# The last two batches of an attention and expert kernel: post-processing in pairs of tiles on two PSUM banks, and one router moved into the main beat

## The edit

For the last two batches (6 and 7) the tiles' `post` starts at slots 11, 12, 19 and 20 in place of 11, 18, 25 and 32. Odd tiles use a second bank, half of `psp`, which the projections don't need any more, and a tile waits for the tile two before it to leave its bank. The router of batch 6 runs its steps 0 to 10 in slots 29 to 39 of the last main beat, and step 11 in slot 0 of the first drain beat; it was in slots 0 to 11 of that drain beat. The router of batch 7 moves in the same way, from the second drain beat to slots 29 to 39 of the first, between the last scatters of batch 6. The scatters of batch 6 and of batch 7 start from slot 1 of their beats (12 before).

```diff
--- before.py
+++ after.py
@@ -196,6 +196,7 @@
             PRE_AT, PRE_EVERY, PRE_PARTS = 2, 9, 11
             POST_AT, POST_EVERY, POST_PARTS = 11, 7, 8
             SCATTER_AT = 12
+            LAST_POST, LAST_ROUTE, ROUTE_PARTS = (0, 1, 8, 9), 29, 12
 
             FIRST_EVERY = 5
 
@@ -204,6 +205,12 @@
 
                 first = isinstance(h, int) and h * 2 + par == 0
                 return (ps1 if first and t % 2 else psp), (2 if first and t else 1)
+
+            def post_bank(h, par, t):
+
+
+                last = isinstance(h, int) and h * 2 + par >= BATCH - 2
+                return (psp[:, 0] if t % 2 else psq[:]) if last else psq[:], last
 
             def beat(steps, h, par, pre=True, main=True, behind=True, late=True):
                 nxt = (h, 1) if par == 0 else (h + 1, 0)
@@ -213,10 +220,16 @@
 
                     ago = [((h, par, p - n) if main else None) if p >= n else
                            ((*prv, PAIRS_OF_HEADS + p - n) if behind else None) for n in (1, 2)]
-                    if late and slot < SCATTER_AT:
+                    if behind and not pre and slot >= LAST_ROUTE:
+                        steps["route"](*prv, slot - LAST_ROUTE)
+                    routed = late and not main
+                    if routed and slot == 0:
+                        steps["route"](h - 1, par, ROUTE_PARTS - 1)
+                    if late and not routed and slot < ROUTE_PARTS:
                         steps["route"](h - 1, par, slot)
+                    first = 1 if routed else SCATTER_AT
                     for n in range(TILES * TOP):
-                        if late and slot == SCATTER_AT + n * (SLOTS - SCATTER_AT) // (TILES * TOP):
+                        if late and slot == first + n * (SLOTS - first) // (TILES * TOP):
                             steps["scatter"](h - 1, par, n)
                     for t in reversed(range(TILES)):
                         k = slot - PRE_AT - PRE_EVERY * t
@@ -224,7 +237,7 @@
                             steps["pre"](*nxt, t, k)
                     steps["main"]((h, par, p) if main else None, *ago, s)
                     for t in reversed(range(TILES)):
-                        k = slot - POST_AT - POST_EVERY * t
+                        k = slot - POST_AT - (POST_EVERY * t if pre else LAST_POST[t])
                         if behind and -1 <= k < POST_PARTS:
                             steps["post"](*prv, t, k)
                     steps["products"](*ago, s)
@@ -547,36 +560,37 @@
                 def post(h, par, t, k):
                     b = h * 2 + par
                     tile, u = b * TILES + t, t % 2
+                    at, two_banks = post_bank(h, par, t)
                     if k == 0:
                         if isinstance(b, int) and tile == 0:
                             pe.wait_ge(s_late, 48)
                         pe.wait_ge(s_oT, 4 * (b + 1))
-                        pe.wait_ge(s_pre, held(tile))
+                        pe.wait_ge(s_pre, held(tile - 1 if two_banks and t else tile))
                         if t == 0:
                             pe.wait_ge(s_pl, held(b * 4))
                         for g in range(KV_HEADS):
-                            last = pe.transpose(psq[:, g * P:(g + 1) * P], oT[par][:, g, t * P:(t + 1) * P], ident)
+                            last = pe.transpose(at[:, g * P:(g + 1) * P], oT[par][:, g, t * P:(t + 1) * P], ident)
                         last.then_inc(s_o_ps, 1)
                     if k == 1:
                         pe.wait_ge(s_y, tile + 1)
                         for c in range(KC):
-                            last = pe.transpose(psq[:, c * P:(c + 1) * P], yb[u][:, c * P:(c + 1) * P], ident)
+                            last = pe.transpose(at[:, c * P:(c + 1) * P], yb[u][:, c * P:(c + 1) * P], ident)
                         last.then_inc(s_yT_ps, 1)
                     if k == 2:
                         pe.wait_ge(s_yT, tile + 1)
                         for c in range(KC):
-                            last = pe.matmul(psq[:, 0:D], yT[u][:, c, :], wo_s[:, c, :],
+                            last = pe.matmul(at[:, 0:D], yT[u][:, c, :], wo_s[:, c, :],
                                              start=(c == 0), stop=(c == KC - 1))
                         last.then_inc(s_att_ps, 1)
                     if k == 5:
                         pe.wait_ge(s_x2n, tile + 1)
                         for c in range(KC):
-                            last = pe.transpose(psq[:, c * P:(c + 1) * P], pay[par][:, t, c * P:(c + 1) * P], ident)
+                            last = pe.transpose(at[:, c * P:(c + 1) * P], pay[par][:, t, c * P:(c + 1) * P], ident)
                         last.then_inc(s_x2T_ps, 1)
                     if k == 6:
                         pe.wait_ge(s_x2T, tile + 1)
                         for c in range(KC):
-                            last = pe.matmul(psq[:, 0:EXPERTS + SHARED], x2T[u][:, c, :], wroute_s[:, c, :],
+                            last = pe.matmul(at[:, 0:EXPERTS + SHARED], x2T[u][:, c, :], wroute_s[:, c, :],
                                              start=(c == 0), stop=(c == KC - 1))
                         last.then_inc(s_pre_ps, 1)
 
@@ -693,6 +707,7 @@
 
                 def post(h, par, t, k):
                     tile, u = (h * 2 + par) * TILES + t, t % 2
+                    at, _ = post_bank(h, par, t)
                     if t == 0 and k == -1:
                         take_o(h, par, KV_HEADS - 1)
                     if k in (0, 3) and isinstance(h, int) and h * 2 + par == BATCH - 1:
@@ -707,15 +722,15 @@
                                       wgu[:, part * width:(part + 1) * width]).then_inc(e_w, 16)
                     if k == 1:
                         act.wait_ge(s_yT_ps, tile + 1)
-                        act.copy(yT[u][:], psq[:, 0:D].rearrange("p (k n) -> p k n", k=KC)).then_inc(s_yT, 1)
+                        act.copy(yT[u][:], at[:, 0:D].rearrange("p (k n) -> p k n", k=KC)).then_inc(s_yT, 1)
                     if k == 5:
                         act.wait_ge(s_x2T_ps, tile + 1)
-                        act.copy(x2T[u][:], psq[:, 0:D].rearrange("p (k n) -> p k n", k=KC)).then_inc(s_x2T, 1)
+                        act.copy(x2T[u][:], at[:, 0:D].rearrange("p (k n) -> p k n", k=KC)).then_inc(s_x2T, 1)
                     if k == 6:
                         act.wait_ge(s_pre_ps, tile + 1)
-                        act.copy(logit[par][:, t, :], psq[:, 0:EXPERTS])
+                        act.copy(logit[par][:, t, :], at[:, 0:EXPERTS])
                         act.wait_ge(s_x2out[u], held(16 * ((h * 2 + par) * 2 + t // 2)))
-                        act.copy(x2[u][:, D:D + SHARED], psq[:, EXPERTS:EXPERTS + SHARED]).then_inc(s_pre, 1)
+                        act.copy(x2[u][:, D:D + SHARED], at[:, EXPERTS:EXPERTS + SHARED]).then_inc(s_pre, 1)
 
                 def route(h, par, k):
                     b = h * 2 + par
@@ -813,9 +828,10 @@
                 def post(h, par, t, k):
                     b = h * 2 + par
                     tile, u = b * TILES + t, t % 2
+                    at, _ = post_bank(h, par, t)
                     if k == 0:
                         dve.wait_ge(s_o_ps, tile + 1)
-                        heads = psq[:].rearrange("p (n d) -> p n d", d=32)
+                        heads = at.rearrange("p (n d) -> p n d", d=32)
                         dve.reciprocal(rden[u][:], heads[:, :, HEAD_D]).then_inc(s_rden, 1)
                         dve.wait_ge(s_rden, tile + 1)
                         dve.wait_ge(s_yT_ps, held(tile - 1))
@@ -826,7 +842,7 @@
                         dve.wait_ge(s_att_ps, tile + 1)
                         dve.wait_ge(s_xb, tile + 1)
                         dve.wait_ge(s_x2out[u], held(16 * (b * 2 + t // 2)))
-                        dve.tensor_tensor(x2[u][:, 0:D], psq[:, 0:D], xb[u][:], ALU.add).then_inc(s_x2, 1)
+                        dve.tensor_tensor(x2[u][:, 0:D], at[:, 0:D], xb[u][:], ALU.add).then_inc(s_x2, 1)
                         dve.wait_ge(s_x2, tile + 1)
                         dve.bn_stats(stat2[u][:], x2[u][:, 0:D]).then_inc(s_stat2, 1)
                         dve.wait_ge(s_stat2, tile + 1)
```

## The program it belongs to

```python
x = x + attn(layernorm(x))          # q, k, v, rope, causal softmax, y @ Wo.T + bo
h = layernorm(x)
logits = h @ gate_w.T               # 64 experts
topv, topi = jax.lax.top_k(logits, 8)
rw = softmax(topv)
W = zeros((N, 64)).at[arange(N)[:, None], topi].set(rw)
gate, up = split(einsum('nh,eih->nei', h, gu_w))
out = einsum('nei,ehi->nh', silu(gate) * up * W[:, :, None], dp_w)
out = out + sigmoid(h @ sh_gate1_w.T) * ((silu(h @ sh_gate_w.T) * (h @ sh_up_w.T)) @ sh_down_w.T)
x = x + out
```

## The kernel as it stood

| | |
|---|---|
| time, median of 3 runs | 1307.79 us (1305.2 to 1310.47) |
| the profiled execution | 1309.67 us, its span 1307.9 us |
| TensorE busy | 1099.2 us (84%) |
| VectorE busy | 712.5 us (54%) |
| ScalarE busy | 679.4 us (52%) |
| GpSimd busy | 730.4 us (56%) |
| scatters of the first stage | 256, 1006 ns each |

### One profiled run, no edit

How to read it: one execution, slowest core, us unless ns; L and a number is a source line. 1 busy time by engine, 2 the same in 40 slices (tenths; PEclk the granted TensorE clock), 3 DMA queues, 4 the chain that set the end, 5 groups by cost and what they waited for, 6 DMA issues and landing times. The chain is left out here.

```text
span 1307.9 us, 26903 instructions
## 1 busy us (share of the span) xinstructions
PE 1099.2 (84%) x7746; PEld 834.8 (64%) x7746; DVE 712.5 (54%) x2210; ACT 679.4 (52%) x1650; POOL 730.4 (56%) x978
## 2 busy tenths in 40 slices
PE   3799999989999989899898440599999999999962
PEld 1566666666666666666566220499888888888840
DVE  2466666757757557577565224122225666666655
ACT  2366665555656545556454000266666666666630
POOL 3111113754737627547375767277777777777740
PEclk8589999999989879899898655699999999999985
DMA  2558766821212203213122972566668999998634
GB/s 87 178 191 279 242 192 206 277 81 50 99 49 90 91 23 102 89 45 103 37 102 76 308 247 110 158 217 218 211 222 317 340 326 339 328 314 286 234 111 169
DMA packets 144735, 233.45 MB, mean 178 GB/s; under 512 B 19831, under 2 KB 122438, under 8 KB 139216
## 3 DMA queue, kind: packets, MB, share of 16 engines
q1 hardware_dynamic: 69776, 101.07, 23.9%
q0 software_dynamic: 27648, 69.28, 14.6%
q10 hardware_dynamic: 47168, 61.35, 14.5%
HBM read 107.32 MB, written 132.66 MB: 183 GB/s over the span
## 5 line engine op out<-in xcount | busy, mean ns | idle before, releaser
L1276 POOL DMA_INDIRECT res_d<-y,dst_i x320 | 320.3, 1001 | 126.1 <-issue 80.2
L795 DVE TENSOR_REDUCE nmax<-ps 128x1 f32<-128x512 f32 (+3 forms) x448 | 225.9, 531 | 155.6 <-PE ps L456 153.8
L406 POOL DMA_INDIRECT rows_d<-pay,slot_i x256 | 257.5, 1006 | 72.5 <-issue 72.3
L665 ACT ACTIVATE wgu_s<-ps 128x512 f32<-128x512 f32 x320 | 191.8, 599 | 172.8 <-PE ps L497 169.9
L454 PE MATMUL ps<-kT,qT 96*128 96x512 f32 (+3 forms) x512 | 195.7, 427 | 10.2 <-DVE nmax L795 9.2
L495 PE MATMUL ps<-qT,kT 128*128 128x512 f32 (+3 forms) x512 | 190.6, 417 | 1.0 <-ACT qT L678 0.9
L1216 PE MATMUL psB<-wgu_s,xT 128*128 x1280 | 172.1, 278 | 0.0
L1234 PE MATMUL psD<-wdp_s,innerT 128*128 x640 | 165.8, 382 | 0.0
L1216 PEld LDWEIGHTS psB<-wgu_s,xT 128*128 128x128 f32 x1280 | 158.1, 194 | 0.5 <-issue 0.4
L454 PEld LDWEIGHTS ps<-kT,qT 96*128 96x128 f32 x512 | 107.2, 209 | 53.0 <-DVE nmax L795 33.5
L1108 ACT COPY xT<-psA 128x512 f32<-128x512 f32 x160 | 94.0, 588 | 82.2 <-PE psA L1205 73.7
(11 more groups left out here) (177 smaller groups left out, 1704.2 us busy)
## 6 DMA issues: line engine op xcount, KB each, us to landing
rows_d<-blank ACTq DMA_DIRECT2D x8, 5440.0 KB, 19.1
xg<-rows_d SPq DMA_DIRECT2D x320, 136.0 KB
yk<-res_d SPq DMA_DIRECT2D x32, 1024.0 KB
wgu_s<-wgu_in ACTq DMA_DIRECT2D x8, 1024.0 KB, 12.8
x_d<-x SPq DMA_DIRECT2D x32, 192.5 KB, 3.0
xs<-x_d SPq DMA_DIRECT2D x32, 192.5 KB
res_d<-y,dst_i POOLq DMA_INDIRECT x320
wgu_s<-x_in SPq DMA_DIRECT2D x32, 128.0 KB, 2.8
```

The source lines that it names most:

```text
L406: pool.indirect_dma_start(rows_d, bass.IndirectOffsetOnAxis(ap=slot_i[par][:, t, k:k + 1], axis=0), pay[par][:, t, :], None).then_inc(s_sc ...
L665: act.activation(pexp[p % 4][:, s, :], ps2[:, (5 * p + s) % 2, :], ACT.Exp, scale=HEAD_D ** -0.5).then_inc(s_exp, 1)
L795: return dve.tensor_reduce(nmax[u][:, tile, heads[0]:heads[-1] + 1], src, AX.X, ALU.max, negate=True)
L1276: pool.indirect_dma_start(res_d, bass.IndirectOffsetOnAxis(ap=dst_i[:, j % G:j % G + 1], axis=0), y[:, j % Y, :], None, bounds_check=ROUTE ...
```

## Timing with the edit

Change in run time: +0.41%.

| | before | changed |
|---|---|---|
| time, median of 23 runs each | 1305.44 us (1301.28 to 1311.84) | 1311.09 us (1304.97 to 1317.64) |
| ratio | | 1.0041, 95% interval 1.0023 to 1.0058 |
| span of the profiled execution | 1307.9 us | 1313.1 us |
| batch 5's slot conversion to batch 7's last scatter | 655.05 to 823.26: 168.2 us | 655.09 to 830.82: 175.7 us |

The changed kernel is 0.4% slower, about 5.4 us. The whole loss lies in the last line: up to 655 us the two traces run level, and the second stage begins 8.0 us behind the last scatter's end in both. The loss there is 7.5 us and the spans are only 5.2 us apart, because the second stage took 2.4 us less in the changed kernel's trace (473.3 against 475.7 us from its first matmul on). Over all eight traces of this document it took 471.4 to 475.7 us, so this part varies by itself.

What follows compares the result with a forecast made beforehand. GpSimd's queue was taken to bound the stretch where the change acts. From 1307.8 us, less 4 for batch 6's router and 5 for batch 7's, plus 1.5 for the third tile's buffer, came about 1300.5 us, range 1293 to 1309.

Steps and rivals of the forecast that it cites:

- GpSimd's queue sets the end of the stage: From batch 6's scatters (721.37 us) to 770.7 us GpSimd runs with hardly a gap, so pairing tiles buys little by itself.
- Batch 6's scatters start about 4 us earlier, thanks to the router: Between batch 5's and batch 6's scatters: at most 7.5 of 16.3 us can go, about 4 us stay as the gain.
- The estimate that TensorE waits some 3 us for the late GpSimd: Batch 6's router in the last main beat: TensorE waits some 3 us for the count step of a late GpSimd.
- Batch 7's router saves nearly 5 us: Router of batch 7, which waits 4.98 us: at most 5 of 13 us go, nearly all, since pairs end post-processing early.
- The third tile's buffer costs 1 to 2 us: Its buffer waits for the first tile's store, 8.6 us to landing, issued only some 10 us before: 1 to 2 us lost.
- The way to the other side: Closer weight loads, late stores, GpSimd stalling in the second pair, router holding up the main beat: 1313 us; slower given 0.08.
- The sum without the buffer: The forecast sum from 1307.8 us with the routers' savings of 4 and 5 us, leaving out the third tile's 1.5 us.
- The prediction's two router terms: Savings from the routers' waits: 4 us for batch 6 and 5 us for batch 7.

## Afterwards

### Why the prediction was wrong

The prediction was 1300.5 us, faster; the kernel became slower, 1311.09 against 1305.44 us. The main cause: with tiles in pairs, GpSimd comes to the x rows of the last batch's third tile 3.4 us after they are asked for, where it was 17 us, and beside 12.58 MB of weight loads the rows of the third and fourth tile took 15.4 and 22.1 us to arrive. GpSimd, which has to issue all scatters in order, stood still for 12.0 and 5.5 us. With the weight loads put behind these two requests, and nothing else altered, the rows came in time and the kernel took 1295.78 us, 0.9936 of before. With the weights as in the change and pairs alone, the routers where they were, it took 1322.95 us, 1.0127. With the kernel before and only the weight loads put later, the ratio was 0.9990, no change beyond the noise, and with pairs alone and the weight loads later it was 0.9974. It takes both, the short lead and the traffic.

- **GpSimd's queue sets the end of the stage.** Right. Its last scatter moved from 823.26 to 830.82 us, and the second stage started 8.0 us behind the scatter's end in both kernels. In the seven kernels beside the one before, the change in the length of GpSimd's sequence and the change in the median time agree within about 4 us.
- **Batch 6's scatters start about 4 us earlier, thanks to the router.** Right in size. They start at 715.61 against 721.37 us, 5.8 us earlier, and 1.6 of that come from the pairs: from the conversion of batch 5's slots to batch 6's first scatter it is 66.3 us before, 64.7 with pairs alone and 60.5 in the changed kernel. The router's part is 4.2 us, or 3.5 with the weight loads later (64.7 to 61.2). The estimate that TensorE waits some 3 us for the late GpSimd was low: 1.2 us for the base sums and 3.8 us for the rank inputs, 5.0 in all.
- **Batch 7's router saves nearly 5 us.** The wait is gone, the saving is not there. Its 4.98 us before the slot conversion have vanished, but the router's steps, now between scatters, brought other waits. From batch 6's first scatter to batch 7's it is 77.3 us with pairs alone and 75.6 in the changed kernel; with the weight loads later 60.1 and 58.7. The move was worth 1.7 and 1.5 us.
- **The third tile's buffer costs 1 to 2 us.** This is the step that failed and turned the sign, and it failed three times. First, the lead: the store was put some 10 us ahead of the buffer's use. With the rows loaded ahead (1302.05 us), VectorE came to the buffer 4.7 us behind the store. Second, the landing: 8.6 us was read in the kernel before, where the weight loads are spread over 38.5 us. In the kernel with the rows loaded ahead they are issued within 19 us, and the store took 12.3 us, so that the buffer's wait was 7.7 us on VectorE, 9.2 us on GpSimd for both tiles. Third, and largest, it looked at one of the two transfers that a tile of the second pair needs. The load of the rows, which stands behind the store in SyncE's queue, was counted at nothing. The trace of before has a landing time for one such load beside the weight loads, 15.3 us (ahead of the weight loads it was 3.0). Set against a lead of 3.4 us this gives 12 us of wait, which is what the third tile measured. So for the third tile the closer spacing of the weight loads was not needed; what it added for the fourth tile's rows (22.1 us) no run shows by itself.
- **The way to the other side.** The prediction named it: weight loads closer together, transfers landing late, GpSimd stalled in the second pair, 1313 us. It was given 8 chances in 100. It is nearly what happened, with the row loads landing last and the stores hidden behind them, and with no loss in the main beat.
- **The sum without the buffer.** The prediction's two router terms alone give 1298.8 us, and 0.9936 of the 1307.8 us that it started from, the ratio with the weights later, is 1299.4. That they agree is luck. The sum put 9 us on the routers and nothing on the pairs; measured in the traces it was 5.1 us for the routers and 3.7 for the pairs.

Where the 7.5 us in the trace come from: 5.8 us are gained up to batch 6's first scatter and 13.3 lost from there to batch 7's. The 13.3 are 17.5 us of waits for rows and 0.9 us for the third tile's sum before a scatter, less the 5.0 us of batch 7's old wait. The smaller changes, 2 us more inside the router's steps among them, cancel.

On the chip's side: the Trainium skill, page "DMA: Bandwidth & Descriptors", section "Issuing engines are not separate DMA queues", says that transfers started by different engines all run on the same 16 DMA engines and interleave. The trace agrees: row loads issued by SyncE took 15.4 and 22.1 us beside weight loads issued by ScalarE, and 3.1 to 3.4 us without them. The same page of the Trainium skill, section "Queues, rings and completion order", says that each DMA engine goes round its queues a packet at a time; no run here shows by which order the row loads got their turn.

### What to carry to other kernels

A denser schedule shortens the lead of every load and store that is tied to it: for each transfer whose buffer is reused, set the new distance from request to use against the longest landing time in that stretch, not the median of a quiet one. Where a tile depends on several transfers, list all of them, since removing the slowest shows the next (here waits of 17.5 us for rows, then 9.2 for buffers). A wait that is moved away is not yet time saved: count the waits that the new place brings (here 5.0 us went and 3.5 came). Bulk loads that are needed late, such as the weights of a later stage, belong behind the small loads of the current one; here that was worth 1% (ratio 0.9936 in place of 1.0041, some 14 us), and nothing beyond the noise in the schedule with long leads.

### What the runs showed of the hardware

A 128 KB row load took 3.1 to 3.4 us with no weight loads under way and up to 22.1 us, by the end of GpSimd's wait, beside 12.58 MB of loads issued by ScalarE. That SyncE issued it, in another queue, did not shield it. A 192.5 KB store took 2.4 to 3.3 us without that traffic, 8.4 to 8.8 with the weight loads spread over 38.5 us, and 12.3 with them issued within 19 us. All twelve weight loads could be issued within 7 us, from 739.3 us on, where the kernel before sends the first at 721.3, and the second stage still began 8.0 us behind the last scatter. The pace of scatters one behind another on GpSimd stayed at 1.27 us a piece in the kernel before both with the DMA engines full (740 to 760 us, share 1.02) and with little to do (800 to 820 us, 0.31).
